# Group 0's chain placed first in the filling, w1 split on ACT and POOL, R on two row tiles, group 0's mix on DVE

**Profiler page.** How to read it: one execution, slowest core, us unless ns; L and a number is a source line. 1 busy time by engine, 2 the same in 40 slices (tenths; PEclk the granted TensorE clock), 3 DMA queues, 4 the chain that set the end, 5 groups by cost and what they waited for, 6 DMA issues and landing times.

```text
span 334.1 us, 6281 instructions
## 1 busy us (share of the span) xinstructions
PE 287.8 (86%) x2116; PEld 123.9 (37%) x2116; DVE 234.9 (70%) x717; ACT 211.8 (63%) x420; POOL 160.9 (48%) x131
## 2 busy tenths in 40 slices
PE   0275450989999999999999999999999999989993
PEld 0264440643334333434344434443344333323331
DVE  4689767648885979698969896969594646732234
ACT  0162431878786968696868777976657667656650
POOL 4463163061487129841995099507730673243060
PEclk9995856779999999999999999999999999999999
DMA  7580000017127201720182016301540156117111
GB/s 209 117 132 2 0 1 0 3 33 184 40 60 168 33 17 37 188 49 0 58 183 52 1 47 171 73 2 37 151 102 0 37 122 133 32 39 182 37 33 31
DMA packets 47264, 23.37 MB, mean 70 GB/s; under 512 B 6896, under 2 KB 46464, under 8 KB 47232
## 3 DMA queue, kind: packets, MB, share of 16 engines
q1 hardware_dynamic: 46032, 22.84, 28.6%
q10 hardware_dynamic: 1200, 0.13, 0.3%
HBM read 20.59 MB, written 2.36 MB: 69 GB/s over the span
## 4 chain that ended last, share of the span: by engine, by line
PE 76%; DVE 7%; ACT 3%; issue 2%; POOL 1%; DVEq 0%
PE bank L768 34%; PE bank L754 25%; PE bank L712 4%; PE bank L725 4%; PE bank L672 2%; PE bank L741 1%; PE bank L699 1%; PE bank L691 1%; DVE hw L1118 1%; PE bank L781 1%; DVE wd L1121 1%; PE bank L804 1%; DVE out_s L1140 1%; ACT sq L515 1%; ACT h L547 1%
## 5 line engine op out<-in xcount | busy, mean ns | idle before, releaser
L547 ACT ACTIVATE h<-bank,b_c 128x1024 f32<-128x1024 f32 x128 | 135.8, 1112 | 44.4 <-PE bank L754 43.7
L768 PE MATMUL bank<-h,w_s 128*64 128x512 f32 x512 | 123.5, 604 | 0.0
L1131 DVE SCALAR_TENSOR_TENSOR wy<-bank,b_c,gb 128x512 f32<-128x512 f32 x64 | 47.5, 746 | 51.1 <-PE bank L768 50.8
L754 PE MATMUL bank<-xt,w_hi 64*128 64x512 f16 x512 | 77.9, 383 | 0.3 <-ACT h L547 0.2
L259 POOL TENSOR_TENSOR acc<-acc,wy 128x512 f32<-128x512 f32 x46 | 65.9, 1432 | 16.5 <-DVE wy L1131 14.1
L259 POOL TENSOR_TENSOR acc<-wy 128x512 f32<-128x512 f32 x8 | 10.1, 1266 | 92.7 <-PE bank L804 85.8
L768 PEld LDWEIGHTS bank<-h,w_s 128*64 128x64 f32 x512 | 31.2, 136 | 53.2 <-issue 51.5
L754 PE MATMUL bank<-xt,w_lo 64*128 64x512 f16 x256 | 49.1, 380 | 0.0
L754 PEld LDWEIGHTS bank<-xt,w_hi 64*128 64x128 f16 x512 | 19.8, 95 | 33.7 <-ACT h L547 12.3
L894 DVE BATCH_NORM_STATS2 st<-x 128x6 f32<-128x64 f32 x128 | 17.7, 211 | 18.7 <-POOL x L375 14.8
L368 POOL TENSOR_TENSOR rstd_y<-veps_y,neg_half 128x8 f32<-128x8 f32 x8 | 14.1, 1757 | 18.7 <-DVE veps_y L1075 18.3
(11 more groups left out here) (123 smaller groups left out, 453.3 us busy)
## 6 DMA issues: line engine op xcount, KB each, us to landing
gb<-gates_dram SPq DMA_DIRECT2D x128, 128.0 KB, 4.7
out_dram<-out_s SPq DMA_DIRECT2D x8, 256.0 KB, 2.3
w<-in_L_ffn_W_dram SPq DMA_DIRECT2D x2, 512.0 KB, 6.1
x<-in_x_dram SPq DMA_DIRECT2D x2, 256.0 KB, 3.3
w_s<-in_L_ffn_W_dram SPq DMA_DIRECT2D x1, 512.0 KB, 8.0
gates_dram<-wdt SPq DMA_DIRECT2D x8, 32.0 KB, 1.8
w_vbd<-in_L_conv_W_in_dram ACTq DMA_DIRECT2D x2, 36.0 KB, 3.3
w_vbd<-in_L_conv_W_in_dram ACTq DMA_DIRECT2D x2, 2.0 KB, 4.5
```

The source lines that it names most:

```text
L547: act.activation(h32[c % BUFS][:, :], z_p[c % 2][:, :], ACT.Gelu, bias=b1_c[:, c:c + 1], scale=1.0 / WSCALE).then_inc(S["h_ready"], 1)
L754: ins = pe.matmul(z_p[c % 2][:, k * HALF:(k + 1) * HALF], w[rows, c * P:(c + 1) * P], xt[g % 2][rows, part * HALF:(part + 1) * HALF], star ...
L768: ins = pe.matmul(y_p[e % 2][k * C:(k + 1) * C, :], w2_s[:, c, :], h32[c % BUFS][:, k * HALF:(k + 1) * HALF], start=(c == HALVES * e), sto ...
L1131: dve.scalar_tensor_tensor(out=wy[e % WBUFS][:, :], in0=y_p[e % 2], scalar=b2_c[:, e:e + 1], in1=gb[e][:, :], op0=ALU.add, op1=ALU.mult).t ...
```

**Old kernel.**

- time, median of three runs: 335.1 us (334.9 to 335.88)
- the profiled execution: 335.99 us, span 334.1 us, mean granted clock 0.952
- PE, PEld busy: 287.8 us (86%), 123.9 us (37%)
- DVE, ACT, POOL busy: 234.9 us (70%), 211.8 us (63%), 160.9 us (48%)
- chain that ended last: PE 76%, DVE 7%, ACT 3%, issue 2%, POOL 1%

**Computes.**

```python
u = _ln_c(x).reshape(B, L, 64)                       # L = 256
xbcdt = u @ W_in                                     # 128 + 16 + 16 + 8 columns
V, B_ssm, C_ssm = ...
dt = softplus(xbcdt[..., 160:] + dt_bias)
KV = einsum('bls,blhp->bhsp', B_ssm, V * (dt * -exp(A_log))[..., None])
y = einsum('bls,bhsp->blhp', C_ssm, KV) + V * D_param
x = x + (layernorm(y) * ln_gamma + ln_beta) @ W_out
t = _ln_t(x)                                         # tokens
gate_logits = t @ Wg + bg
top_w, top_i = top_k(gate_logits, 2); top_w = softmax(top_w)
for e in range(8):
    out += w_dense[:, e:e+1] * (gelu(t @ W1[e] + b1[e], exact) @ W2[e] + b2[e])
x = x + out
```

**Patch.**

- The three loads of x become four (groups 0, 1, 2 and 3, 4 to 7), and the later ones stand behind the loads of `w_vbd` and of the expert weights. `w_vbd` and `w1` get semaphores of their own, so that their splits wait for nothing else.
- The lists of `fill()` on all four engines are put in another order: group 0's steps come earlier than steps of groups 1 to 3 and than weight preparation. On ACT, the squares of group 1 now come before the copy of group 0's flipped input.
- The split of `w1` moves from DVE to ACT (scale by 16 in place, then copy to f16, in two halves of columns) and POOL (the subtraction that gives the low half). PE waits for the low half only after group 0's logits.
- R (`rg_of`): the four matmuls contracted over all 128 rows, in two calls per group; now each contracts only over the 64 rows that hold its image's state, one in the upper and one in the lower half of the rows alternately, in one call.
- For group 0 alone, o is scaled and added to x on DVE and not on POOL.

```diff
@sync
-            for n, (g, end) in enumerate(((0, 1), (1, 2), (2, GROUPS))):
+            def load_x(n):
+                g, end = X_LOADS[n]
...
+            load_x(0)
+            load_x(1)
             sp.dma_start(b1_r[:, :], b1.rearrange("e (c p) -> (e c) p", p=P)).then_inc(b1_loaded, 16)
+            sp.wait_ge(vbd_loaded, 16 * 4)
+            load_x(2)
             sp.wait_ge(conv_loaded, N_CONV)
...
+            load_x(3)
@gpsimd
+            def low_w1(part):
+
+                cols = slice(part * EXPERTS * HIDDEN // 2, (part + 1) * EXPERTS * HIDDEN // 2)
+                pool.wait_ge(w1_high, part + 1)
+                ins = pool.tensor_tensor(w1_lo[:, cols], w1_2[:, cols], w1_hi[:, cols], ALU.subtract)
+                if part == 1:
+                    ins.then_inc(w_split_lo, 1)
+
             def fill():
                 scales_in(0)
+                low_half(0)
                 scales_in(1)
-                low_half(0)
                 low_half(1)
+                add_bw(0)
                 scales_in(2)
-                add_bw(0)
+                low_half(2)
+                low_w1(0)
+                scales_in(3)
+                inner_scales(0)
+                low_half(3)
+                scales(0)
+                low_w1(1)
                 add_bw(1)
-                low_half(2)
                 add_bw(2)
-                scales_in(3)
-                low_half(3)
-                finish_mix(0)
                 add_bw(3)
-                scales(0)
@scalar
+            def scale_w1(part):
+
+                cols = slice(part * EXPERTS * HIDDEN // 2, (part + 1) * EXPERTS * HIDDEN // 2)
+                if part == 0:
+                    act.wait_ge(w1_loaded, 32)
+                act.activation(w1_2[:, cols], w1_2[:, cols], ACT.Copy, scale=WSCALE).then_inc(w1_scaled, 1)
+                act.wait_ge(w1_scaled, part + 1)
+                act.copy(w1_hi[:, cols], w1_2[:, cols]).then_inc(w1_high, 1)
...
             def fill():
                 copy_ut(0)
+                for part in range(3):
+                    copy_vbd(0, part)
+                exp_a_log()
+                softplus(0)
+                copy_ut(1)
                 prepare_weights()
                 for part in range(3):
-                    copy_vbd(0, part)
-                copy_ut(1)
-                softplus(0)
+                    copy_vbd(1, part)
                 copy_rg_const()
                 copy_b1()
-                for part in range(3):
-                    copy_vbd(1, part)
-                copy_ut(2)
-                softplus(1)
                 copy_kvt(0)
                 copy_kg(0)
+                softplus(1)
+                scale_w1(0)
+                scale_w1(1)
+                copy_ut(2)
+                for b in range(IMAGES):
+                    squares(0, b)
                 for part in range(3):
                     copy_vbd(2, part)
+                copy_kvt(1)
+                copy_kg(1)
+                copy_ut(3)
                 softplus(2)
                 gelu_tables()
                 for b in range(IMAGES):
-                    squares(0, b)
-                copy_kvt(1)
-                copy_kg(1)
-                copy_ut(3)
+                    squares(1, b)
                 flip_out(0)
-                for b in range(IMAGES):
-                    squares(1, b)
                 tanh_of(0)
@tensor
-            def rg_of(g, pair):
-
-                if pair == 0:
-                    pe.wait_ge(S["kg_sbuf"], g + 1)
-                elif g < 2:
+            def rg_of(g):
+
+                pe.wait_ge(S["kg_sbuf"], g + 1)
+                if g == 0:
+                    pe.wait_ge(S["ut_sbuf"], 2)
+                elif g == 1:
                     pe.wait_ge(S["ut_sbuf"], 3)
                 elif g < GROUPS - 1:
                     pe.wait_ge(S["vbd_sbuf"], 3 * (g + 1) + 3)
                 else:
                     pe.wait_ge(S["wdt_sbuf"], g - 1)
-                for b in range(2 * pair, 2 * pair + 2):
-                    ins = pe.matmul(rg_p[:, pair, b % 2 * RG:(b % 2 + 1) * RG], wc_t[:, b, :], kg[:, :],
-                                    start=(b % 2 == 0), stop=True, skip_group_check=True)
+                for j in range(2):
+                    for pair in range(2):
+                        rows = slice(pair * C, (pair + 1) * C)
+                        ins = pe.matmul(rg_p[:, pair, j * RG:(j + 1) * RG], wc_t[rows, 2 * pair + j, :], kg[rows, :],
+                                        start=(j == 0), stop=True, skip_group_check=True)
                 ins.then_inc(S["rg_psum"], 1)
...
             def fill():
                 transposes(0)
-                prepare_weights()
                 for part in range(3):
                     vbd_of(0, part)
+                prepare_weights()
                 transposes(1)
-                prepare_rg_const()
                 for part in range(3):
                     vbd_of(1, part)
-                transposes(2)
+                prepare_rg_const()
                 kv_of(0)
                 kg_of(0)
-                rg_of(0, 0)
-                rg_of(0, 1)
+                rg_of(0)
+                transposes(2)
+                for b in range(IMAGES):
+                    y_of(0, b)
                 for part in range(3):
                     vbd_of(2, part)
-                for b in range(IMAGES):
-                    y_of(0, b)
                 kv_of(1)
                 kg_of(1)
-                rg_of(1, 0)
-                rg_of(1, 1)
+                rg_of(1)
                 transposes(3)
-                flip(0)
                 for b in range(IMAGES):
                     y_of(1, b)
+                flip(0)
                 pe.wait_ge(w_split, 1)
                 logits_of(0)
+                pe.wait_ge(w_split_lo, 1)
...
             def turn(g):
                     if p == 2 and has(b):
-                        rg_of(b, 0)
+                        rg_of(b)
...
-                    if p == 2 and has(b):
-                        rg_of(b, 1)
@vector
+            def finish_first_mix():
+
+                dve.wait_ge(S["rstd_y_ready"], 1)
+                dve.wait_ge(S["o_copied"], IMAGES)
+                dve.tensor_tensor(om[:, :, :], o_s[:, :, :], over(rstd_y, C), ALU.mult).then_inc(S["om_ready"], 1)
+                dve.wait_ge(S["om_ready"], 1)
+                dve.wait_ge(S["xbw_ready"], 1)
+                xg = group_of(x1, 0, TILES * C)
+                dve.tensor_tensor(xg, xg, flat(om), ALU.add).then_inc(S["x1_ready"], 1)
...
             def fill():
                 centre_in(0)
                 stats_in(1)
                 scale_in(0)
+                split_vbd()
                 centre_in(1)
                 scale_in(1)
                 prepare_weights()
-                stats_in(2)
-                finish_weights()
-                centre_in(2)
                 step_inputs(0)
                 split_b(0)
-                scale_in(2)
+                finish_weights()
                 steps(0)
                 scale_v(0)
+                stats_in(2)
+                centre_in(2)
                 step_inputs(1)
+                scale_in(2)
+                add_constant(0)
+                steps(1)
                 stats_in(3)
-                steps(1)
                 split_b(1)
                 scale_v(1)
-                add_constant(0)
+                inner_variance(0)
                 centre_in(3)
                 scale_in(3)
+                split_router_weights()
                 step_inputs(2)
-                steps(2)
-                inner_variance(0)
-                split_expert_weights()
+                finish_first_mix()
+                ffn_stats(0)
                 add_constant(1)
-                split_b(2)
-                ffn_stats(0)
                 ffn_norm(0)
                 ffn_split(0)
+                split_b(2)
+                steps(2)
                 scale_v(2)
                 top_two(0)
                 gate_weights(0)
```

More of the change, by code:

```diff
@@ L170, in build @@
         prep_dve, prep_pe, prep_act = sem("prep_dve"), sem("prep_pe"), sem("prep_act")
-        w_split = sem("w_split")
-        x_in = [sem("x_in0"), sem("x_in1"), sem("x_in_rest")]
+        w_split, wg_high, exp_a = sem("w_split"), sem("wg_high"), sem("exp_a")
+        vbd_loaded, w1_loaded, w1_scaled, w_split_lo = (
+            sem("vbd_loaded"), sem("w1_loaded"), sem("w1_scaled"), sem("w_split_lo"))
+        X_LOADS = ((0, 1), (1, 2), (2, 4), (4, GROUPS))
+        x_in = [sem(f"x_in{g}") for g, end in X_LOADS]
         w1_high, vbd_high, vbd_split = (sem(n) for n in "w1_high vbd_high vbd_split".split())
@@ L259, in add_expert @@
             eng.tensor_tensor(acc[:, :], first[:, :], wy[e % WBUFS][:, :], ALU.add).then_inc(S["acc_added"], 1)
-        N_CONV, N_FFN = 16 * 11, 16 * 6
+        N_CONV, N_FFN = 16 * 7, 16 * 4
         PREP_WC_PSUM, PREP_WVD_PSUM, PREP_MEAN, PREP_BW_PSUM, PREP_RGC, PREP_B1 = range(1, 7)
```

(52 more changed lines are left out.)

**After the run.** The kernel now needs 3.5% less time.

The changed kernel takes 323.96 us (median; 323.49 to 324.43, four runs) beside 335.49 us for the kernel before on the same chip: a ratio of 0.9653 with a 95% interval of 0.9623 to 0.9683, 11.5 us faster. The profiled execution took 323.49 us with a span of 321.7 us, 12.4 us less than before. The time lies 0.04 us inside the upper end of the range of the prediction, and two of the four runs (324.06 and 324.43 us) lie beyond it; it is 5.5 us above the likeliest case.

A forecast was written before the change was run, and what follows sets the result against it. PE was taken to bound the kernel once the expert products run, behind a filling of waits through all engines. 335.1 - 12.5 (filling) - 4.8 (turns) = 317.8, with a little given back 318.5 us; range 312 to 324.

The forecast's parts named there:

- the likeliest case: The whole kernel's predicted time, 318.5 us, within a range of 312 to 324; faster was given a chance of 0.95.
- an earlier first expert product: Filling: with group 0's steps reordered, the first product starts near 50 us, not 62.52; 12.5 us gone.
- R on two row tiles: Turns: pairs of R's matmuls overlap on PE, an estimated 0.8 us saved a turn, six times, 4.8 us.
- DVE and POOL working at once: A little time given back for both engines working together, which moved the sum from 317.8 to 318.5 us.
- The steps up to group 0's statistics: Filling: group 0's squares at about 30 us, behind some 4 us of w1 copies on ACT, and x1 at 38.
- The step of the filling that failed: Filling: the split of group 0's normalised rows placed at 44.5 us, with the first product near 50.
- A term that cancelled: Filling, on ACT: group 1's squares ahead of the flip's copy return about 3 us, already included in the 12.5.
- The mark that the sum went by: Filling: every us by which the first expert product starts earlier should come off the end.
- The step of the turns that failed: Turns: every us of PE work taken away should come off the end; 0.8 us a turn, six times.
- The prediction's fear that R's two waits, now one, would hold PE: Turns: the merged wait costs PE 0.5 us a turn, part of a 338 us case; slower had chance 0.02.

**Why the range held and the likeliest case was 5.5 us too low.**

The prediction put 335.1 us down to 318.5, and the kernel took 323.96 us (335.49 before on the same chip). It had two terms: 12.5 us from an earlier first expert product, and 4.8 us from R on two row tiles, less 0.7 us for DVE and POOL working at once. Against the 11.8 us left of the first the runs show 10.0, and against the 4.8 us 1.7 to 2.0. Both terms missed to the same side. That the range, which ended at 324, held by 0.04 us was luck: two of the four runs lie beyond it.

**The main cause of the gain: group 0 gets through the filling sooner.** With R's matmuls put back to contract over full rows and all else of the change kept, the kernel took 325.95 us, 10.0 us below the kernel before on the same chip (335.92). So 10.0 us of the gain come from the new order, the moved w1 split, the mix on DVE and R in one call together, and 1.7 to 2.0 us from the row tiles. In the traces of the kernel before and the changed one the second statistics of group 0 (of `x1`, ahead of its router and experts) start at 39.65 us for 52.61, its gates are ready on DVE (`wd`) at 57.25 us for 65.95, the first expert product starts at 53.43 us for 62.52, and PE transposes group 1's expert input at 69.19 us for 79.97. The last of these differs by 2.1 us more than the gates do, and most of that is the clock of PE. Before, PE waited 1.33 us for ACT at 68.0 us, and then had a low granted clock; these are the windows of 3 us there (sum, busy us and instructions of PE, PEld, DVE, ACT and POOL, granted clock, DMA share, GB/s), and behind them the one with the same steps of PE in the changed kernel:

```profile
69.00:72.00 3.00, 2.67 (x14) 1.36 (x16) 1.50 (x12) 1.12 (x7) 1.36 (x2) 0.62 0.05 11
72.00:75.00 3.00, 3.00 (x16) 1.23 (x14) 2.11 (x8) 2.81 (x3) 1.65 (x1) 0.82 0.27 74
...
60.00:63.00 3.00, 2.37 (x22) 1.57 (x24) 1.18 (x9) 2.04 (x7) 1.67 (x2) 1.00 0.05 11
```

From 70 to 73 us the clock stood at 0.50, 1.2 GHz. The same projection and expert products, up to R, took PE 3.32 us before (69.81 to 73.13) and 1.67 us in the changed kernel (61.05 to 62.72), which had 1.00, 2.4 GHz, though PE had waited 1.10 us for ACT there too. So 1.65 us of the 2.1 is the clock; the rest is R's 1.03 us less, of which a new wait of 0.52 us took half. How the 10.0 us divide among the parts of the reordering was tested for one part alone: with the split of w1 back on DVE the kernel took 324.92 us, so that this part gave about 1 us, with intervals that overlap.

**The steps up to group 0's statistics came nearly as foreseen.** Group 0's squares were foreseen at about 30 us and start at 29.23; its x1 at 38 us, and it is done at 39.6, 1.6 us late, with 1.9 us lost on the way beside POOL, as shown next.

**The step of the filling that failed: POOL's work was taken as nearly free.** The prediction has group 0's normalised rows split at 44.5 us; they were split at 50.6. These are the four DVE instructions and POOL's two groups beside them in the changed kernel:

```profile
43.28 2.62 DVE L961 SCALAR_TENSOR_TENSOR xc<-msum,x 128x512 f32<-128x512 f32 x1
45.93 1.63 DVE L968 TENSOR_TENSOR xf<-xc,rstd 128x512 f32<-128x512 f32 x1
47.60 1.37 DVE L1101 CAST xs<-xf 128x512 f16<-128x512 f32 x1
49.00 1.63 DVE L1103 TENSOR_TENSOR xs<-xf,xs 128x512 f16<-128x512 f32 x1
```

```profile
43.15 2.19 POOL L399 TENSOR_TENSOR w_lo<-w,w_hi 128x1024 f16<-128x1024 f32 x1
45.31 4.78 POOL L367 TENSOR_TENSOR x<-x,bw 128x512 f32<-128x512 f32 x3
```

With POOL's additions and half of its subtraction moved away from them, the same four took 0.68, 0.69, 0.43 and 0.69 us, so 4.8 us were lost here, and 1.9 us more at 27.20 us, where dt of group 1 took 2.15 us for 0.22 beside POOL's first half of the subtraction (26.46 to 29.25). The centring starts 0.13 us behind POOL's subtraction and ends 0.56 us behind its end: it looks blocked rather than slowed. The Trainium skill, page "SBUF — State Buffer", section "Who interferes with whom", has it so: a DVE instruction with two SBUF inputs and a GpSimd instruction that reads SBUF contend, and the one that issues second blocks until the first is done. The row above agrees, 2.62 us of duration for 0.68 us of work. The cast of the third row has one input and was long as well, 1.37 us for 0.43.

With POOL's pieces in the filling cut down (the additions to one tile of eight, the w1 subtractions to 64 of 1024 columns, so that part of the result is left out) the kernel took 320.43 us, 3.5 us below the changed kernel (3.2 us by the ratios, each to the kernel before on its own chip), and the rows were split at 45.06 us. That is what these pieces of POOL's work cost the end; the prediction had 0.7 for all of POOL's. Moving the pieces did not help. With the additions behind the split of group 0's rows, and half of the subtraction earlier, the kernel took 324.56 us, and other instructions of DVE's list were long instead (3.16 us for 1.26, 1.28 for 0.22). With the additions behind group 0's gap between its two best logits it took 323.29 us, within the noise of the changed kernel: the gap came 2.1 us earlier, but the forming of the gates took it back. DVE had nearly no idle time in this stretch (9.48 and 9.72 us busy in 30 to 40 and 40 to 50 us), so each of the places tried lay beside work that the gates wait for.

**A term that cancelled.** The prediction let group 1's squares, which now stand ahead of the flip's copy on ACT, cost about 3 us. They cost nothing, because DVE was so late that they ended at 49.27 us, ahead of the flip at 50.69. With POOL's work cut down they did cost it: PE waited 3.24 us for that copy, and 1.19 us in the changed kernel, so about 2 us.

**The mark that the sum went by failed.** The prediction held that every us by which the first expert product starts earlier comes off the end. The product came 9.1 us earlier, and the part of the change that moves it brought 10.0 us. With POOL's additions later and the flip's copy ahead of group 1's squares, it came another 2.5 us earlier, at 50.92 us, and the kernel took 324.8 us: nothing of it reached the end, because ACT's first gelu stood behind the tanh of the gates. The gates are the better mark; they came 8.7 us earlier.

**The step of the turns that failed: a us of PE work less is not a us of the end.** The term was 0.8 us for each of six turns. R shrank by more, from 1.84 to 0.81 us: with full rows and one call it took 1.57 us, so the tiles halve it, and the other 0.27 us came from making one call of two. The Trainium skill, page "TensorE: Matmul & The Clock Gate", section "The mechanism" in the part on row and column tiling, says that matmuls in different row groups overlap; the halving agrees with it. But three full turns went only from 34.50 to 34.40 us each, and a fourth by 1.04. Undoing the row tiles alone cost 1.7 to 2.0 us, for the 4.8 predicted. What took the rest is a new wait, one that the trace of the kernel before doesn't list, though it was near: there the transposes of the next group's expert input, which need the bank that R was in, start 0.23 us after DVE has summed R (148.39 us, the sum ending at 148.16) in those three turns. In the fourth they start 1.94 us after it, and there the whole 1.03 us of R came off. The new wait in the changed kernel (who waited, for whom, us in total, times, longest):

```profile
PE bank L789 <- DVE rg L1112: 4.0, 5, 0.9
```

With the sum of R put ahead of one weighing (0.66 us) in DVE's list, and nothing else changed, the kernel took 321.5 us, 2.5 us less, and those turns 33.75 us. PE busy for 187.56 of 190 us said that PE was the holder, but not by how much. The prediction's fear that R's two waits, now one, would hold PE was not borne out: no such wait is listed.

**What stays open.** Why 2.6 us earlier gates gave only 1.5 us with POOL's additions alone cut to one tile of eight is seen in part (DVE waited 1.24 us for the load of the gates). The two repairs, less work for POOL and the earlier sum of R, were not run together. What keeps the clock low after one wait of PE and not after a similar one is open too.

**What to carry to other kernels.**

Ahead of moving work from DVE to POOL, or moving POOL's work about, ask what runs on DVE at that time: where DVE's list holds the end, two-input instructions on POOL cost it time wherever they lie (4.8 us for 7.0 us of POOL's here). Before counting a saving on the busiest engine, look in the trace for how long each of its inputs has been ready when it comes to it; such a slack caps the gain (of 1.03 us saved, 0.10 came off where it was 0.23 us, and all where it was 1.94), and the first thing to try afterwards is to move that input ahead in the list of the engine that makes it. Measure a filling by the last thing that the loop needs from it (here the gates), not by the first product: 2.5 us of the product alone gave nothing.

**What the runs showed of the hardware that was not expected.**

- DVE instructions of 0.2 to 0.7 us took up to 2.6 us beside an elementwise instruction on POOL: 2.15 us for dt (0.22 alone), 2.62 us for the centring (0.68), 1.37 us for a cast with one input (0.43).
- Small instructions are hit too: `gate`, 128x8 elements, took 1.25 us beside POOL's additions and 0.17 us without them.
- After a wait of 1.33 us PE's granted clock was 0.50 (1.2 GHz) from 70 to 73 us in the kernel before; after one of 1.10 us in the changed kernel it stayed at 1.00 (2.4 GHz).
- R's four f32 matmuls contracted over 64 rows, alternately in the upper and lower half, took 0.81 us together; over 128 rows 1.57 us in one call and 1.84 us in two.
